# Moving the output stores and the sorting transfers of a two-image pipeline to other places in its schedule

## The diff under test

The store of an image leaves the step "back" and becomes the step "store" of its own, about 0.56 units (even images) or 0.73 units (odd images) after it; the waits on its landing are keyed to the new step. "fetch" goes from -4.95 to -5.76. The four packing steps go from (-4.046, -3.564, -3.331, -2.611) to (-4.063, -3.676, -3.424, -2.795), and the image loads, which are placed 0.144 behind the packing of the quarter before, with them. Some other intervals shift or shrink by up to 0.022.

```diff
-FINISH = ((1.016, 1.084), (1.072, 1.165))
+FINISH = ((1.016, 1.084), (1.072, 1.145))
-EXPERT = ((1.374, 1.997), (1.266, 1.872))
-GATE = ((1.464, 1.665), (1.347, 1.401))
-BIAS = ((1.602, 1.743), (1.581, 1.692))
-NORM_A = ((-1.483, -1.351), (-1.672, -1.474))
+EXPERT = ((1.374, 1.997), (1.267, 1.882))
+GATE = ((1.464, 1.665), (1.347, 1.379))
+BIAS = ((1.602, 1.743), (1.585, 1.71))
+NORM_A = ((-1.472, -1.34), (-1.672, -1.474))
...
-STACK = ((-1.043, -0.983), (-1.082, -0.936))
-VALUE = (-1.013, -0.998)
+STACK = ((-1.043, -1.0), (-1.082, -0.936))
+VALUE = (-1.012, -0.998)
...
-PACK = (-4.046, -3.564, -3.331, -2.611)
-FETCH = -4.95
-LOAD_LEAD, EMBED_LAG = 0.144, 0.22
+PACK = (-4.063, -3.676, -3.424, -2.795)
+STORE = (2.555, 2.602)
+FETCH = -5.76
+LOAD_LEAD, EMBED_LAG = 0.144, 0.217
...
-            + [(g + VALUE[b], ("v", g))])
+            + [(g + VALUE[b], ("v", g)), (g + STORE[b], ("store", g))])
...
-                    elif kind == "back":
-                        emptied(sp, turn, st)
+                    elif kind == "store":
+                        emptied(sp, turn, ("back", st[1]))
...
-                    stored = sum(st[0] == "back" and st[1] % 2 == b for st in steps)
+                    stored = sum(st[0] == "store" and st[1] % 2 == b for st in steps)
...
-                out_no = [ranks(steps, lambda st: st[0] == "back" and st[1] % 2 == b) for b in range(2)]
+                out_no = [ranks(steps, lambda st, b=b: st[0] == "store" and st[1] % 2 == b) for b in range(2)]
...
-                        counted(v, out_dma[g % 2], out_no[g % 2], ("back", g - 2), 16)
+                        counted(v, out_dma[g % 2], out_no[g % 2], ("store", g - 2), 16)
```

## The program it belongs to

```python
h = p @ W_embed + b_embed + sin_positional_encoding(N, HIDDEN)[None]
for i in range(3):
    hw = h @ W_gcn[i]
    agg = hw * snorm
    agg = agg.at[:, dst].add(hw[:, src] * enorm)
    h = jax.nn.relu(agg + b_gcn[i])
h = jnp.concatenate([h @ W_out + b_out, txt], axis=1)
q, k, v = heads(x @ Wq.T + bq), heads(x @ Wk.T + bk), heads(x @ Wv.T + bv)   # x = layernorm(h)
attn = softmax(einsum('bhnd,bhmd->bhnm', q, k) * SCALE)
h = h + einsum('bhnm,bhmd->bhnd', attn, v) @ Wo.T + bo                       # heads merged, through bf16
h = h + shared_mlp(x) + sum_of_top2_experts(x)                               # x = layernorm(h)
```

## Baseline

| | |
|---|---|
| median of 3 runs | 5438.16 us (5431.46 to 5438.84) |
| profiled execution, its own time | 5431.24 us |
| its span | 5429.4 us |
| TensorE busy | 4924.5 us, 91% |
| VectorE, ScalarE, GpSimd busy | 64%, 55%, 23% |
| mean granted TensorE clock | 0.932 |
| chain that ended last | TensorE 55%, issue 14%, DMA 11%, SyncE's queue 6% |

### One profiled run, no edit

One profiled execution on the slowest core, in us unless ns is written; L12 is line 12 of the kernel. 1 busy time (PEld: TensorE's weight loads), 2 busy tenths in 40 slices (PEclk: granted clock), 3 DMA queues, 4 the chain that ended last, 5 costly groups with the idle time before them and its releaser, 6 DMA issues.

```text
span 5429.4 us, 81305 instructions
## 1 busy us (share of the span) xinstructions
PE 4924.5 (91%) x29710; PEld 3279.8 (60%) x29710; DVE 3488.8 (64%) x7660; ACT 3009.4 (55%) x6161; POOL 1264.1 (23%) x1169
## 2 busy tenths in 40 slices
PE   5388999999999999999999999999999999999997
PEld 3255665666665666666566666566666656666654
DVE  3166666666666666666766666766666676666674
ACT  0035556556655655555555565565655555556565
POOL 1112222122222212222222222221222222222112
PEclk8689999999999999999999999999999999999998
DMA  1332332332333233233232233333323333323220
GB/s 42 86 78 62 88 74 72 80 72 70 75 86 72 74 80 68 69 81 78 71 76 66 70 80 81 73 78 77 71 69 82 79 73 73 80 66 71 53 44 6
DMA packets 193397, 386.00 MB, mean 71 GB/s; under 512 B 74986, under 2 KB 118634, under 8 KB 193002
## 3 DMA queue, kind: packets, MB, share of 16 engines
q1 hardware_dynamic: 191978, 379.91, 30.9%
q10 hardware_dynamic: 1024, 0.89, 0.1%
HBM read 309.13 MB, written 109.26 MB: 77 GB/s over the span
## 4 chain that ended last, share of the span: by engine, by line
PE 55%; issue 14%; DMA 11%; DVE 7%; SPq 6%; ACT 3%; POOL 2%; POOLq 0%; DVEq 0%; ACTq 0%; another core or an unknown queue 0%
PE ps L1129 10%; PE ps L1141 9%; PE ps L1120 9%; DMA k_stack<-qk_scratch 8%; PE ps L1177 7%; SPq L637 6%; DVE neg_max_halves L893 5%; PE ps L1195 4%; PE ps L1259 3%; PE ps L1168 3%; PE ps L1153 2%; PE ps L1238 2%; PE ps L1183 2%; DMA image_rows<-image_by_row 2%; ACT probs L777 1%
## 5 line engine op out<-in xcount | busy, mean ns | idle before, releaser
L893 DVE TENSOR_REDUCE neg_max_halves<-ps 123x1 f32<-123x432 f32 (+1 forms) x3584 | 2026.2, 598 | 928.4 <-PE ps L1141 912.0
L777 ACT ACTIVATE probs<-ps 123x432 f32<-123x432 f32 x3584 | 1700.0, 540 | 898.4 <-PE ps L1120 865.9
L1141 PE MATMUL ps<-k_stack,q_stack 96*123 96x432 f32 x3584 | 1353.2, 413 | 236.3 <-DMA k_stack<-qk_scratch 212.2
L1120 PE MATMUL ps<-q_stack,k_stack 97*123 97x432 f32 x3584 | 1277.7, 402 | 48.1 <-ACT probs L777 17.7
L1141 PEld LDWEIGHTS ps<-k_stack,q_stack 96*123 96x123 f32 x3584 | 671.6, 195 | 625.3 <-issue 469.4
L1120 PEld LDWEIGHTS ps<-q_stack,k_stack 97*123 97x123 f32 x3584 | 666.6, 193 | 338.9 <-issue 120.7
L1129 PE MATMUL ps<-probs,v_and_one 123*32 123x432 f32 x7168 | 815.4, 570 | 15.0 <-ACT probs L777 15.0
L840 ACT ACTIVATE hidden<-ps,plain_w 128x432 f32<-128x432 f32 x640 | 397.2, 629 | 216.0 <-PE ps L1195 215.3
L1177 PE MATMUL ps<-adjacency,parts_hi 112*128 112x392 f32 x1344 | 463.2, 345 | 3.2 <-DVE parts_lo L915 3.2
L1177 PE MATMUL ps<-adjacency,parts_lo 112*128 112x392 f32 x1344 | 459.6, 342 | 0.0
L1129 PEld LDWEIGHTS ps<-probs,v_and_one 123*32 123x32 f32 x7168 | 188.9, 114 | 404.3 <-issue 283.1
(11 more groups left out here) (156 smaller groups left out, 6331.1 us busy)
## 6 DMA issues: line engine op xcount, KB each, us to landing
image_rows<-image_by_row SPq DMA_DIRECT2D x256, 586.9 KB
q_stack<-qk_scratch SPq DMA_DIRECT2D x256, 216.0 KB, 7.8
k_stack<-qk_scratch SPq DMA_DIRECT2D x256, 216.0 KB, 8.1
image_by_row<-in_x SPq DMA_DIRECT2D x192, 196.0 KB
qk_scratch<-parts_hi SPq DMA_DIRECT2D x64, 432.0 KB, 2.5
qk_scratch<-parts_lo SPq DMA_DIRECT2D x64, 432.0 KB, 3.3
out<-tokens SPq DMA_DIRECT2D x64, 215.2 KB
tokens_next<-in_txt SPq DMA_DIRECT2D x64, 19.2 KB
```

Of the source, the lines that this page charges most:

```text
L777: act.activation(P[:, (g * 2 * NB + unit) % SLOTS, h, :], T[0:BLK, 0:HW], ACT.Exp, scale=SCALE).then_inc(free[r], 1)
L893: v.tensor_reduce(NM[:, qb * HEADS + h, half:half + 1], T[0:BLK, 0:keys], AX.X, ALU.max, negate=True).then_inc(free[r], 1)
L1120: mm = pe.matmul(T[0:BLK, 0:cn], KS[:, g % 2, h, kb * BLK:(kb + 1) * BLK], QS[:, g % 2, h, c0:c0 + cn], start=True, stop=True)
L1141: mm = pe.matmul(T[0:BLK, 0:cn], QS[0:SHIFT_ROW, g % 2, h, qb * BLK:(qb + 1) * BLK], KS[0:SHIFT_ROW, g % 2, h, c0:c0 + cn], start=True, st ...
```

## Expected

TensorE was taken to bound the steady state; of at most 212 us of idle and 88 us of clock loss about two thirds, 200 us, would go: 5438 less 200 is about 5240 us, range 5160 to 5400 us.

## Measured

Faster: a run takes 5.6% less time than it did.

The changed kernel takes 5130.97 us (median; 5123.31 to 5142.53) against 5435.17 us, a ratio of 0.9442 (95% interval 0.9422 to 0.9462): 304 us faster. Its profiled span is 5129.8 us.

The account below looks back on a forecast made before the run.

Parts of the forecast that it names:

- Which wait ends last: TensorE's max matmuls wait for the last stack load once per pair of images: 212.2 us in 32 waits, 6.6 us each.
- That the clock pays back: Behind each wait TensorE's granted clock is 0.75 for 11 us, losing about 2.75 us; 32 times that is 88 us.
- That only two thirds of 300 us would be gained: Of at most 300 us of TensorE idle and clock loss, about 200 us goes, because some waits only shift.
- my own two terms: At most TensorE's idle for the stack loads goes, 212 us, and the clock's loss with it, 88 us.
- What in the change does it: On SyncE's queue, store, sorting transfers and third quarter's image load leave the stretch; stack loads leave some 7 us earlier.
- The other side: Image load waits for GpSimd's packing, 12.9 us each, holding up scratch write and stack loads: 170 us more; chance of slower 0.11.

## Looking back

### Why the prediction was right in kind and wrong in size

The change made the kernel 304 us faster (5435.17 to 5130.97 us). The main cause is the place of the image loads, of one above all. In the kernel before, the load of the third quarter stood between the write of queries and keys to DRAM and the stack loads that bring them back, once in every pair of images, and TensorE waited for those stack loads about 5.6 us in a pair, 212.2 us in all with the 37.2 us of the first image. With the packing and the image loads alone in their new places that wait falls to 44.0 us and the kernel takes 5201.47 us, 240 us less. With the one load alone moved it takes 5288.67 us, 149 us less.

Which wait ends last: right. I named TensorE's wait for the last stack load, and it fell from 212.2 to 22.3 us. What is left is the wait of the first image, which my 6.6 us for each of 32 waits had averaged in.

That the clock pays back: right, and a little low. I gave 88 us for the slower clock behind each wait (0.75 of full speed, between the two levels of 1.2 and 2.4 GHz); TensorE's busy time fell by 120 us with the same matmuls, and by 100 us where all transfers were moved and the steps' intervals left as they were. This loss does not go with the length of the waits, as the runs show: with the one load alone moved the waits fell from 212.2 to 92.0 us and the busy time by only 26 us, with packing and image loads moved the waits fell to 44.0 us and the busy time by 85 us. The Trainium skill ("TensorE: Matmul & The Clock Gate", "Part 1: The HAM clock gate") says that the clock is halved when the engine has been idle and released by activity; the trace agrees, with a granted clock of 1.00 in the stretch of stack traffic and behind it once there is no idle time.

That only two thirds of 300 us would be gained: wrong, and this is the step that failed. From the idle time that could go at most (212 us) and the clock's loss with it (88 us) I took a third off, 100 us, "because some waits will only shift", and no row stood behind that. I also put the shifted intervals of the compute steps and stack loads at nothing, and gave no reason. With the old intervals and all transfers in their new places the kernel took 5172.36 us, 263 us less than before: the wait for the stack loads fell by 190 us, and only 34 us of it came back as longer waits for the row maxima. The intervals were worth the other 41 us. Without them the time would have been in my range, which ended at 5160 us and left out the full size that my own two terms gave, 5138 us. That this full size comes so near to the measured time is luck in part: idle fell by 180 us and not 212, busy time by 120 us and not 88, and the intervals have a share in both.

What in the change does it: half right. I listed the image loads, the store and the sorting transfers alike (the title names only the last two), and took it that stack loads which leave 7 us earlier land 7 us earlier. They do leave that much earlier, the last one 13.7 us after the write instead of 21.1 us; but with the stores alone moved it left after 13.9 us, and TensorE's wait grew from 5.6 to 9.7 us in a pair. That the 7 us fitted the wait was luck; what counts is whether the image load still runs when the stack loads start. The sorting transfers alone are worth nothing (5434.64 us, ratio 0.999): they are issued behind the stack loads. The stores alone make it slower (5535.84 us, ratio 1.0173), because without the store the stack loads start while the image load is still running, and the two slow each other: the stack traffic of an image takes 26.5 us instead of 15.5. A wait that keeps them apart brings it back to 15.2 us and that kernel to 5362.59 us. With the image load out of the way the other parts do help: stores and sorting transfers moved too give 5172.36 us (which of the two does it was not tried), and the shifted intervals the last 41 us (they were not tried by themselves).

The other side, that the image load's wait for the packing would hold up the write behind it: it did not come about, since packing moved with the load. SyncE waits 1409 us for packing instead of 450, but in the stretch shown the load goes out 16 us ahead of the write. Where the load alone was moved and packing left, it went out only about 6 us ahead and part of the gain was lost.

The Trainium skill ("DMA: Bandwidth & Descriptors", "Queues, rings and completion order") says that descriptors are consumed in ring order on each DMA engine. The traces do not name the engine of a packet, but their counts fit that: with the one load alone moved, the last quarter of the write's packets (64 of 256) went only some 8 us after its first ones, as the image load ahead of it, on a quarter of the engines, ended. The Trainium skill also says (same page, "Why a DMA increments its semaphore by 16 and not by 1") that a transfer uses the largest number of engines, up to 16, that divides the slowest dimensions of both its access patterns; the image load's are 4 in the source and 96 in the destination, which makes 4 of 16, and the trace shows a share of 0.25 at 104 GB/s for it.

### What to carry to other kernels

Where a critical load lands late, look at what was issued on its queue before it, how long that moves data and at what share of the DMA engines, and move that first; what is issued behind it may cost nothing. When an idle time on the engine that sets the pace is taken away, take off for shifted waits only what a row shows: here 34 of 190 us came back, where I had taken off a third. Taking a small transfer out from between two large ones can let the two overlap, and that can cost more than the small transfer did.

### What the runs showed of the hardware

A transfer with a quarter of the DMA engines' share (the image load, 6260 bytes a packet) took 239 to 271 ns a packet alone and 846 to 1114 ns beside the stack loads, in means over 2 us. The stack traffic of an image took 26.5 us beside it (median, stores alone moved) against 15.1 to 15.5 us in every kernel where the image load was through first.

The stack loads fill all DMA engines and move only 116 GB/s (share 1.03), where the scratch write moved 293 GB/s at a share of 0.81, as this stretch of the trace before shows. Each stack load goes to 16 partitions. The Trainium skill ("SBUF — State Buffer", "Door 1: The DMA port swizzle") gives 16 partitions in a row four of 16 ports, and by its 435 GB/s for all I estimate 109 GB/s; the trace is near that, a little above, and no run here changed the partitions.

```profile
2626.00:2628.00 2.00, 1.90 (x8) 0.94 (x6) 1.72 (x4) 1.98 (x6) 0.00 (x0) 1.00 0.81 293
```
